# Cross-attention block with a binarized FFN on eight cores: x on its own queue, its turn ahead of the keys' product, the residual in f32r parts, narrower size sums

## The chip, the cores and the metric

One Trainium2 chip, all 8 cores. Each core takes one half (256 queries) of one of the 4 sequences and works alone. The metric is the device time of the slowest core, in microseconds.

## The reference

```python
x = x + xattn(layernorm(x), ctx, ctx, Wq, bq, Wk, bk, Wv, bv, Wo, bo)   # x: (4, 512, 256), 16 heads of 16
x = x + ffn(layernorm(x), w1, b1, w2, b2)                              # 256 -> 1024 -> 256
# xattn: scores = q k^T / 4, only where |query - key| <= 64, softmax over keys, then @ v, then @ Wo.T + bo
# ffn:   bw = mean(|w|, axis=1) * sign(w);  h = gelu(x @ bw1.T + b1);  out = h @ bw2.T + b2
# all float32
```

## The kernel before

A core holds 256 queries (two tiles of 128, `TT`) and 320 keys (`NK`: its own and 64 of the neighbouring half), all 256 channels as two chunks of 128 (`C`). Every loop is unrolled, and the order of each engine's work is written out by hand; engines meet at semaphores alone. An f32 matmul shows in the profile as two MATMUL instructions (two halves), an f32r matmul and a transpose as one.

*Loads.* SyncE issues all of them in one queue (L220 to L227): x, then `first` (ctx turned, and the first half of the key weights), `second` (first half of the query weights, small tables, the biases, and the first half of the value weights), `rest` (second halves of the key, query and value weights), `bo`, w1, w2, wo.

*Head.* TensorE runs `keep_busy(3)`: three f32 matmuls of 512 columns on ones, whose result nobody reads (L540, L635). Then the key's product for chunk 0 (L637, recorded at helper L543), then the transposes of the normalized x (L642), the query's product (L649), the first half of the value's product (L650), and the scores of chunk 0 (L652, recorded at L562 and L569). VectorE fills `ones`, `edge16` and half of the table `v_ones`, takes the statistics of x (L401, L403), GpSimd the inverse root (L241, L243), VectorE normalizes (L412). ScalarE adds the key bias (L354, recorded at L351), copies half of the turned x (L356), VectorE the other half (L471). Then VectorE builds three and GpSimd one of the four blocks of the block-diagonal keys `k_diag` (L418, L247), for which `scores` waits (L553, L554).

*Attention.* Four units of four heads, two per chunk. TensorE makes the scores in three banks for each unit, VectorE the maxima (L431, L441, L443), TensorE subtracts them (`shift`, L581), ScalarE takes exponentials (L340), TensorE multiplies with values and ones (`context`, L593), VectorE divides (L452, L456), TensorE turns the result (L617), ScalarE adds the value bias (L371, L375). `scores(1)` waits for q_t of chunk 1 (VectorE, L485) and the key blocks of chunk 1 (four on GpSimd, L309). The first half of the second value product stands ahead of `scores(1)`, the other half behind it.

*Projection.* x + bo (GpSimd, L306) is put into the output banks by an f32 matmul with the identity (L680), the output projection is added (L622): chunk 0 of both tiles, transposes of chunk 1 of both tiles, chunk 1 of both tiles. Both tiles' sums go through a second layernorm.

*Sizes of the weights.* The means of |w1| come from absolute values on VectorE (L488), a sum on GpSimd (`size1`, L321), and TensorE, which sums over partitions with ones: `total_size` (L629), eight matmuls of 256 equal columns of which one each is read; they stand behind the projection and ahead of the turn of the second normalized tile (L705). Then the FFN: hidden chunks (L719), Gelu on ScalarE (L388), parts hi and lo (L522, L191), second product (L734), last sum and store (L533, L230).

Of the kernel before, what the change touches and what calls it, by code (L numbers as in the profile page):

```python
# [5 lines left out]
ALU = mybir.AluOpType  # L6
ACT = mybir.ActivationFunctionType
AX = mybir.AxisListType
F32 = mybir.dt.float32
# [4 lines left out]
P = 128  # L14
# [23 lines left out]
LAST = 3  # L38
WARM = 3

# [16 lines left out]
C_BIAS = C_EDGE + 2 * KB  # L57
C_WV = C_BIAS + 4 * C + FC
C_END = C_WV + C * P
ROW = HALF + HU  # L60
# [17 lines left out]

def xattn_ffn_kernel(nc, x, ctx_wk, wq_tables, w_rest, wo_t, w1_t, w2_t, bo, out):
    with ExitStack() as ctx:  # L80
        def sb(name, shape, dt=F32):
            return ctx.enter_context(nc.sbuf_tensor(name, shape, dt))

        def sem(name):
            return ctx.enter_context(nc.semaphore(name))
# [12 lines left out]
        second = sb("second", [P, C_END])  # L98
        rest = sb("rest", [P, 3, C, P])
        wo = sb("wo", [P, C, D])  # L100
# [9 lines left out]
        bq, bk, bv, b2 = (second[:, C_BIAS + C * i:C_BIAS + C * (i + 1)] for i in range(4))  # L110
        b1 = second[:, C_BIAS + 4 * C:C_WV]
        wk1, wq1 = rest[:, 0, :, :], rest[:, 1, :, :]
        wv = (second[:, C_WV:C_END].rearrange("p (c n) -> p c n", c=C), rest[:, 2, :, :])
        head_mask = second[:, C_HEAD:C_HEAD + HU]
        delta = second[:, C_DELTA:C_DELTA + KB]
        ident = sb("ident", [P, P])
        quad_ones = sb("quad_ones", [P, P], F32R)
# [5 lines left out]

        x_in, x_bo = sb("x_in", [P, TT, D]), sb("x_bo", [P, TT, D])
        stats1, mv1, rstd1 = sb("stats1", [P, TT, 6]), sb("mv1", [P, TT, 2]), sb("rstd1", [P, TT])
        norm1, norm1_t = sb("norm1", [P, TT, D]), sb("norm1_t", [P, C, NQ])
# [16 lines left out]

        x_loaded, first_loaded, second_loaded, rest_loaded = (
            sem(n) for n in ("x_loaded", "first_loaded", "second_loaded", "rest_loaded"))
        w1_loaded, w2_loaded, bo_loaded, wo_loaded = (
# [14 lines left out]
        v_turned, v_ready, v_ready_dve = sem("v_turned"), sem("v_ready"), sem("v_ready_dve")  # L161
        x_bo_ready = sem("x_bo_ready")

# [54 lines left out]
        @block.sync  # L218
        def _(sp):
            sp.dma_start(x_in[:, :, :], x).then_inc(x_loaded, 16)  # L220
            sp.dma_start(first[:, :, :], ctx_wk).then_inc(first_loaded, 16)
            sp.dma_start(second[:, :], wq_tables).then_inc(second_loaded, 16)
            sp.dma_start(rest[:, :, :, :], w_rest).then_inc(rest_loaded, 16)
            sp.dma_start(bo_row[:, :], bo.partition_broadcast(P)).then_inc(bo_loaded, 16)
            sp.dma_start(w1[:, :, :], w1_t).then_inc(w1_loaded, 16)
            sp.dma_start(w2[:, :, :], w2_t).then_inc(w2_loaded, 16)
            sp.dma_start(wo[:, :, :], wo_t).then_inc(wo_loaded, 16)  # L227
            for c in range(C):
                sp.wait_ge(y_ready, c + 1)
                sp.dma_start(out[:, c, :], y[:, c, :]).then_inc(stored, 16)  # L230
            sp.wait_ge(stored, 16 * C)

        @block.gpsimd
        def _(pool):
# [16 lines left out]
            def values(m, heads):  # L251
                pool.wait_ge(v_turned, m + 1)
                for p in heads:
# [11 lines left out]
            pool.affine_select(ident[:, :], ones[:, :], [[-1, P]], ALU.is_equal, 0.0, base=0,  # L265
                               channel_multiplier=1).then_inc(ident_ready, 1)
            pool.wait_ge(ident_ready, 1)
            pool.wait_ge(quads_cleared, 1)
# [25 lines left out]
            key_block(0, HU - 1).then_inc(k_diag_pool, 1)  # L294
            pool.memset(v_ones[:, 2:UNITS, :, :], 0.0).then_inc(v_zeroed_pool, 1)
            pool.wait_ge(k_diag_pool, 1)
            pool.wait_ge(v_zeroed_pool, 1)
            pool.wait_ge(v_zeroed, 1)
# [32 lines left out]
        @block.scalar  # L331
        def _(act):
            act.wait_ge(ones_ready, 1)
            act.activation(act_slot[:, :], ones[:, 0:1], ACT.Exp)
# [14 lines left out]
            def add_bias(dst, src, bias, made, n, ready):  # L349
                act.wait_ge(made, n)  # L350
                act.activation(dst, src, ACT.Identity, bias=bias).then_inc(ready, 1)  # L351

            act.wait_ge(second_loaded, 16)
            add_bias(k_t[:, 0, :], bank[k_bank][:, 0:NK], bk[:, 0:1], k_made, 1, k_ready)  # L354
            act.wait_ge(norm1_turned, 1)
            act.activation(norm1_t[:, 0, :], bank[norm1_bank[0]][:, 0:NQ], ACT.Identity).then_inc(norm1_t_act, 1)  # L356
            add_bias(q_t[:, 0, :], bank[q_bank[0]][:, 0:NQ], bq[:, 0:1], q_made, 1, q0_ready)
# [39 lines left out]
        def _(dve):  # L397
# [65 lines left out]
            dve.memset(edge16[:, :], 0.0).then_inc(edges_zeroed, 1)  # L463
            dve.memset(v_ones[:, 0:2, :, :], 0.0).then_inc(v_zeroed, 1)
            dve.wait_ge(x_loaded, 16)
            for t in range(TT):
                statistics(x_in[:, t, :], stats1, mv1, rstd1, stats1_ready, t)
            for t in range(TT):
# [13 lines left out]
            unit_max(1)  # L482
            turn_values(0)
            dve.wait_ge(q_made, 2)
            dve.tensor_scalar(q_t[:, 1, :], bank[q_bank[1]][:, 0:NQ], bq[:, 1:2], None,  # L485
                              ALU.add).then_inc(q1_ready, 1)
            dve.wait_ge(w1_loaded, 16)
            dve.tensor_scalar(abs1[:, :, :].bitcast(U32), w1[:, :, :].bitcast(U32), 0x7FFFFFFF, None,  # L488
                              ALU.bitwise_and).then_inc(abs1_ready, 1)
            for u in (2, 3):  # L490
# [9 lines left out]
            dve.wait_ge(context_made, 2)  # L500
            divide(0, 0, TT)
            for t in range(TT):
                dve.wait_ge(context_made, 4 + t)
                divide(1, t, 1)
# [32 lines left out]
        def _(pe):  # L537
            def keep_busy(n):
                for _ in range(n):
                    pe.matmul(bank[spare_bank][:, :], ones[:, :], part(ones[:, :], [0, 4], [1, P]), start=True, stop=True)  # L540

# [72 lines left out]
            def turn_attention(m, t):  # L614
# [3 lines left out]
                if m == 1 or t == TT - 1:  # L618
                    ins.then_inc(attn_turned, 1)

            def attention_out(t, m):
                ins = pe.matmul(bank[proj_bank[t]][:, 0:D], attn[:, m, P * t:P * (t + 1)], wo[:, m, :],  # L622
                                start=False, stop=(m == C - 1), skip_group_check=True)
                if m == C - 1:
                    ins.then_inc(proj_made, 1)

            def total_size(size, b, n, made, last, width):

                ins = pe.matmul(bank[b][:, n:n + width], size[:, P * n:P * (n + 1)],  # L629
                                part(ones[:, :], [0, -(-width // P)], [1, min(width, P)]), start=True, stop=True)  # L630
                if n == last:
                    ins.then_inc(made, 1)

            pe.wait_ge(ones_ready, 1)
            keep_busy(WARM)  # L635
            pe.wait_ge(first_loaded, 16)
            project(bank[k_bank][:, 0:NK], wk0, ctx_in, k_made)  # L637
            pe.wait_ge(ident_ready, 1)
            for t in range(TT):
                pe.wait_ge(norm1_ready, t + 1)  # L640
                for c in range(C):
                    ins = pe.transpose(bank[norm1_bank[c]][:, P * t:P * (t + 1)],  # L642
                                       norm1[:, t, P * c:P * (c + 1)], ident[:, :])
                    if t == TT - 1:
                        ins.then_inc(norm1_turned, 1)
            pe.wait_ge(second_loaded, 16)
            pe.wait_ge(norm1_t_act, 1)
            pe.wait_ge(norm1_t_dve, 1)
            project(bank[q_bank[0]][:, 0:NQ], wq0, norm1_t, q_made)  # L649
            product(bank[v_bank][:, 0:NK], wv[0], ctx_in, 0)  # L650
            pe.wait_ge(q0_ready, 1)
# [8 lines left out]
            shift(1)  # L660
            pe.wait_ge(v_turned, 1)
            product(bank[v_bank][:, 0:NK], wv[1], ctx_in, 0)
            pe.wait_ge(q1_ready, 1)
            scores(1)
            product(bank[v_bank][:, 0:NK], wv[1], ctx_in, 1).then_inc(v_made, 1)
            shift(2)
# [10 lines left out]
            context(3)  # L677
            pe.wait_ge(x_bo_ready, 1)
            for t in range(TT):
                pe.matmul(bank[proj_bank[t]][:, 0:D], ident[:, :], x_bo[:, t, :], start=True, stop=False,  # L680
                          skip_group_check=True)
            pe.wait_ge(wo_loaded, 16)
            pe.wait_ge(attn_ready, 1)
            for t in range(TT):
                attention_out(t, 0)
            for t in range(TT):
                turn_attention(1, t)
            for t in range(TT):
# [3 lines left out]
            for n in range(FC):  # L692
                total_size(size1, alpha1_bank, n, alpha1_made, FC - 1, NQ)

# [128 lines left out]
```

## Time and profile before

| | us |
|---|---|
| median of 3 runs | 52.4 (52.34 to 52.77) |
| profiled execution, its own time | 52.35 |
| its span, slowest core | 50.6 |
| spans of all cores | 48.9 to 50.6 |
| TensorE busy (matmuls) | 44.3, 88% of the span |
| VectorE, ScalarE, GpSimd busy | 29.9, 22.3, 22.8 |

The time is measured around the program, the span runs from the first to the last instruction of the core in the profile. Starts are in us from the span's start. A matmul's row shows how long it is in flight, so rows of neighbours overlap; the pace of a run of matmuls is read from the chain, where each piece of time stands once.

### The profile page before, as it was taken

The page shows a single profiled execution, that of the slowest core. Times are in us where ns is not written, and L with a number is a line of the kernel's source. Part 1 is how long each engine was busy: PE and PEld are TensorE (multiplying, and loading weights), DVE is VectorE, ACT ScalarE, POOL GpSimd, SP SyncE. Part 2 cuts the span into 40 slices and gives each one's busy share as a digit, 9 for nine tenths or more (in the row PEclk, how much of TensorE's full clock was granted, in tenths as well). Part 3 has the DMA queues.
Part 4 walks back from the last instruction along what each step waited for, and adds up shares of the span by engine and source line. Part 5 has one row for each costly group of instructions (what it writes and reads, how often), then busy time and mean ns, then how long its engine had stood idle before and what let it go on. Part 6 is the DMA issues. An engine that isn't in the chain of part 4 may idle for free.

```text
span 50.6 us, 1092 instructions; the slowest of 8 cores (48.9 to 50.6 us)
## 1 busy us (share of the span) xinstructions
PE 44.3 (88%) x422; PEld 34.3 (68%) x422; DVE 29.9 (59%) x76; ACT 22.3 (44%) x42; POOL 22.8 (45%) x49
## 2 busy tenths in 40 slices
PE   1999998668999999978999999979999899999700
PEld 1525055628977859926878777848888899999500
DVE  2819601990799995799982305206770649997510
ACT  3800004230004889943669960057104999960000
POOL 5822704989300999897069900000995001450000
PEclk9999999999999999999999999999999999999999
DMA  0399997999998100000000000000000000000032
GB/s 0 79 275 108 249 309 199 180 318 291 317 395 316 66 0 13 0 0 0 0 0 19 0 0 0 0 0 13 0 6 0 0 0 0 0 0 0 0 129 79
DMA packets 1445, 4.25 MB, mean 84 GB/s; under 512 B 160, under 2 KB 544, under 8 KB 1184
## 3 DMA queue, kind: packets, MB, share of 16 engines
q1 hardware_dynamic: 1440, 4.19, 28.7%
q8 instruction: 3, 0.05, 0.4%
q14 instruction: 2, 0.02, 0.1%
HBM read 3.93 MB, written 0.26 MB: 83 GB/s over the span
## 4 chain that ended last, share of the span: by engine, by line
PE 83%; DVE 5%; issue 3%; ACT 2%; DVEq 0%; ACTq 0%
PE bank L543 13%; PE bank L593 13%; PE bank L540 11%; PE bank L562 9%; PE bank L719 8%; PE bank L629 7%; PE bank L734 7%; PE bank L581 5%; PE bank L622 4%; PE bank L680 2%; DVE part_max L431 2%; DVE y L533 2%; PE bank L569 1%; ACT k_t L351 1%; PE bank L617 1%
## 5 line engine op out<-in xcount | busy, mean ns | idle before, releaser
L431 DVE TRANSPOSE_TENSOR_REDUCE part_max<-bank 128x16 f32<-128x512 f32 (+2 forms) x12 | 6.3, 568 | 2.5 <-PE bank L569 2.5
L593 PE MATMUL bank<-v_ones,probs 128*64 128x68 f32 (+1 forms) x176 | 6.6, 229 | 0.0
L562 PEld LDWEIGHTS bank<-q_t,k_diag 64*128 64x128 f32 x80 | 5.5, 187 | 1.5 <-ACT q_t L351 1.1
L540 PE MATMUL bank<-ones 128*128 128x512 f32 x6 | 5.5, 1088 | 1.1 <-DVE ones L462 1.1
L340 ACT ACTIVATE probs<-bank 128x512 f32<-128x512 f32 (+2 forms) x12 | 5.1, 500 | 2.8 <-PE bank L581 2.8
L593 PEld LDWEIGHTS bank<-v_ones,probs 128*64 128x64 f32 (+1 forms) x176 | 5.4, 127 | 1.3 <-issue 0.6
L562 PE MATMUL bank<-q_t,k_diag 64*128 64x160 f32 (+4 forms) x80 | 5.7, 279 | 0.6 <-ACT q_t L351 0.6
L351 ACT ACTIVATE k_t<-bank,second 128x320 f32<-128x320 f32 x2 | 1.1, 528 | 11.0 <-PE bank L543 11.0
L196 POOL COPY v_ones<-v_t 32x320 f32<-32x320 f32 x6 | 3.6, 607 | 2.1 <-DVE v_t L425 1.9
L247 POOL TENSOR_SCALAR k_diag<-k_t,second 128x320 f32<-128x320 f32 x5 | 2.6, 533 | 4.0 <-ACT k_t L351 4.0
L388 ACT ACTIVATE hid<-bank,second,alpha 128x256 f32<-128x256 f32 x8 | 4.1, 568 | 0.5 <-PE bank L719 0.4
L345 ACT ACTIVATE sign<-w 128x1024 fp32r<-128x1024 f32 x4 | 4.2, 1062 | 0.0
L629 PE MATMUL bank<-ones,size 128*128 128x256 f32 (+1 forms) x20 | 4.1, 349 | 0.0
L540 PEld LDWEIGHTS bank<-ones 128*128 128x128 f32 x6 | 1.8, 328 | 3.2 <-issue 2.1
L241 POOL TENSOR_TENSOR rstd<-mv,eps 128x1 f32<-128x1 f32 x2 | 0.4, 189 | 7.9 <-DVE mv L403 7.9
L734 PE MATMUL bank<-hid_lo,sign 128*128 128x256 f32 x16 | 3.9, 280 | 0.0
L734 PE MATMUL bank<-hid_hi,sign 128*128 128x256 f32 x16 | 3.9, 281 | 0.0
L191 POOL TENSOR_TENSOR hid_lo<-hid,hid_hi 128x256 fp32r<-128x256 f32 x2 | 1.5, 736 | 5.3 <-DVE hid_hi L522 5.3
L629 PEld LDWEIGHTS bank<-ones,size 128*128 128x128 f32 x20 | 3.6, 190 | 0.4
L581 PE MATMUL bank<-max_diag,quad_ones 128*128 128x512 f32 (+1 forms) x12 | 3.3, 387 | 0.5 <-DVE max_diag L443 0.5
L191 DVE TENSOR_TENSOR hid_lo<-hid,hid_hi 128x256 fp32r<-128x256 f32 x6 | 3.4, 570 | 0.2
L719 PE MATMUL bank<-n_hi,sign 128*128 128x256 f32 x16 | 3.2, 292 | 0.1
(89 smaller groups left out, 87.3 us busy)
## 6 DMA issues: line engine op xcount, KB each, us to landing
w<-w_t SPq DMA_DIRECT2D x2, 1024.0 KB, 12.3
first<-ctx_wk SPq DMA_DIRECT2D x1, 448.0 KB, 5.4
rest<-w_rest SPq DMA_DIRECT2D x1, 384.0 KB, 6.7
second<-wq_tables SPq DMA_DIRECT2D x1, 314.0 KB, 5.9
x_in<-x SPq DMA_DIRECT2D x1, 256.0 KB, 3.0
wo<-wo_t SPq DMA_DIRECT2D x1, 256.0 KB, 13.2
y_out<-y SPq DMA_DIRECT2D x2, 128.0 KB, 1.8
bo_row<-bo SPq DMA_DIRECT2D x1, 128.0 KB, 9.0
```

The costliest lines, as they stand in the source:

```text
L191: return eng.tensor_tensor(lo, whole, hi.bitcast(F32), ALU.subtract)
L340: act.activation(probs[:, u, 2 * NQ * n + a:2 * NQ * n + b], score_bank(u, n)[:, a:b], ACT.Exp, scale=SCALE).then_inc(probs_ready, 1)
L345: act.activation(dst.rearrange("p a b -> p (a b)")[:, width * half:width * (half + 1)], w.rearrange("p a b -> p (a b)")[:, width * half:wi ...
L431: own.mark(dve.tensor_reduce(top[:, (2 * NQ * n + a) // KB:(2 * NQ * n + b) // KB], score_bank(u, n)[:, a:b].rearrange("p (a b) -> p a b", ...
L540: pe.matmul(bank[spare_bank][:, :], ones[:, :], part(ones[:, :], [0, 4], [1, P]), start=True, stop=True)
L543: return pe.matmul(to, w[:, c, :], src[:, c, :], start=(c == 0), stop=(c == C - 1))
L562: pe.matmul(score_bank(u, n)[:, at + KB * i0:at + KB * i1], k_diag[rows, m, j, :], q_t[rows, m, KB * i0:KB * i1], start=(k == 0), stop=Fal ...
L581: pe.matmul(to, quad_ones[:, :], top, start=False, stop=True, skip_group_check=True).then_inc(shifted, 1)
L593: return pe.matmul(to[q0 % P:q0 % P + width, at + ROW * side:at + ROW * (side + 1)], probs[:, u, slot + q0:slot + q0 + width], v_ones[:, u ...
L629: ins = pe.matmul(bank[b][:, n:n + width], size[:, P * n:P * (n + 1)], part(ones[:, :], [0, -(-width // P)], [1, min(width, P)]), start=Tr ...
L719: ins = pe.matmul(bank[hidden_bank[n % RING]][:, 0:NQ], sign1[:, c, P * n:P * (n + 1)], (n2_hi, n2_lo)[h][:, c, :], start=(h == 0 and c == 0),
L734: ins = pe.matmul(bank[ffn_bank[c]][:, 0:NQ], sign2[:, n, P * c:P * (c + 1)], (hid_hi, hid_lo)[h][:, n, :], start=(n == 0 and h == 0), sto ...
```

## The change

- x is issued from ScalarE's queue, ctx stays on SyncE and is first there. The first half of the value weights leaves `second` and becomes a load of its own behind it.
- GpSimd fills its half of `v_ones` behind the identity, ahead of its small tables, instead of behind its first key block. VectorE makes a copy of the identity as f32r ahead of the statistics of x.
- `keep_busy` runs widths 512, 512 and 256. The transposes of x stand ahead of the key's product, and ScalarE's copy of the turned x ahead of the key bias.
- VectorE turns the first values behind q_t of chunk 1. The absolute values of w1 go from there to behind the first divide. Both halves of the second value product stand behind `scores(1)`.
- VectorE splits x + bo into two f32r parts, `x_hi` and `x_lo` = (x + bo) - `x_hi`. TensorE adds both through the f32r identity. Residual, projection of chunk 0 and transposes of chunk 1 are interleaved by tile.
- `total_size` for w1 uses 128 columns in place of 256.

```diff
-WARM = 3
+WARM = (512, 512, 256)
...
-C_WV = C_BIAS + 4 * C + FC
-C_END = C_WV + C * P
+C_END = C_BIAS + 4 * C + FC
...
+        wv0, rest = sb("wv0", [P, C, P]), sb("rest", [P, 3, C, P])
...
+        wv = (wv0, rest[:, 2, :, :])
...
+        ident, ident_r = sb("ident", [P, P]), sb("ident_r", [P, P], F32R)
...
+        x_hi, x_lo = sb("x_hi", [P, TT, D], F32R), sb("x_lo", [P, TT, D], F32R)
...
         @block.sync
         def _(sp):
-            sp.dma_start(x_in[:, :, :], x).then_inc(x_loaded, 16)
             sp.dma_start(first[:, :, :], ctx_wk).then_inc(first_loaded, 16)
             sp.dma_start(second[:, :], wq_tables).then_inc(second_loaded, 16)
+            sp.dma_start(wv0[:, :, :], wv_t).then_inc(wv0_loaded, 16)
             sp.dma_start(rest[:, :, :, :], w_rest).then_inc(rest_loaded, 16)
...
             pool.affine_select(ident[:, :], ones[:, :], [[-1, P]], ALU.is_equal, 0.0, base=0,
                                channel_multiplier=1).then_inc(ident_ready, 1)
+            pool.memset(v_ones[:, 2:UNITS, :, :], 0.0).then_inc(v_zeroed_pool, 1)
+            pool.wait_ge(v_zeroed_pool, 1)
...
             key_block(0, HU - 1).then_inc(k_diag_pool, 1)
-            pool.memset(v_ones[:, 2:UNITS, :, :], 0.0).then_inc(v_zeroed_pool, 1)
             pool.wait_ge(k_diag_pool, 1)
-            pool.wait_ge(v_zeroed_pool, 1)
...
         @block.scalar
         def _(act):
+            act.dma_start(x_in[:, :, :], x).then_inc(x_loaded, 16)
             act.wait_ge(ones_ready, 1)
             act.activation(act_slot[:, :], ones[:, 0:1], ACT.Exp)
...
+            act.wait_ge(norm1_turned, 1)
+            act.activation(norm1_t[:, 0, :], bank[norm1_bank[0]][:, 0:NQ], ACT.Identity).then_inc(norm1_t_act, 1)
             act.wait_ge(second_loaded, 16)
             add_bias(k_t[:, 0, :], bank[k_bank][:, 0:NK], bk[:, 0:1], k_made, 1, k_ready)
-            act.wait_ge(norm1_turned, 1)
-            act.activation(norm1_t[:, 0, :], bank[norm1_bank[0]][:, 0:NQ], ACT.Identity).then_inc(norm1_t_act, 1)
...
             dve.memset(v_ones[:, 0:2, :, :], 0.0).then_inc(v_zeroed, 1)
+            dve.wait_ge(ident_ready, 1)
+            dve.tensor_copy(ident_r[:, :], ident[:, :]).then_inc(ident_r_ready, 1)
             dve.wait_ge(x_loaded, 16)
...
             unit_max(1)
-            turn_values(0)
             dve.wait_ge(q_made, 2)
             dve.tensor_scalar(q_t[:, 1, :], bank[q_bank[1]][:, 0:NQ], bq[:, 1:2], None,
                               ALU.add).then_inc(q1_ready, 1)
-            dve.wait_ge(w1_loaded, 16)
-            dve.tensor_scalar(abs1[:, :, :].bitcast(U32), w1[:, :, :].bitcast(U32), 0x7FFFFFFF, None,
-                              ALU.bitwise_and).then_inc(abs1_ready, 1)
+            turn_values(0)
...
             divide(0, 0, TT)
+            dve.wait_ge(x_bo_ready, 1)
+            own.mark(dve.tensor_copy(x_hi[:, :, :], x_bo[:, :, :]))
+            own.wait()
+            dve.tensor_tensor(x_lo[:, :, :], x_bo[:, :, :], x_hi[:, :, :].bitcast(F32),
+                              ALU.subtract).then_inc(x_split, 1)
+            dve.wait_ge(w1_loaded, 16)
+            dve.tensor_scalar(abs1[:, :, :].bitcast(U32), w1[:, :, :].bitcast(U32), 0x7FFFFFFF, None,
+                              ALU.bitwise_and).then_inc(abs1_ready, 1)
             for t in range(TT):
                 dve.wait_ge(context_made, 4 + t)
                 divide(1, t, 1)
...
-            def keep_busy(n):
-                for _ in range(n):
-                    pe.matmul(bank[spare_bank][:, :], ones[:, :], part(ones[:, :], [0, 4], [1, P]), start=True, stop=True)
+            def keep_busy(widths):
+                for n in widths:
+                    pe.matmul(bank[spare_bank][:, 0:n], ones[:, :], part(ones[:, :], [0, n // P], [1, P]),
+                              start=True, stop=True)
...
+            def residual(t):
+                for n, half in enumerate((x_hi, x_lo)):
+                    pe.matmul(bank[proj_bank[t]][:, 0:D], ident_r[:, :], half[:, t, :], start=(n == 0), stop=False,
+                              skip_group_check=True)
...
-                ins = pe.matmul(bank[b][:, n:n + width], size[:, P * n:P * (n + 1)],
-                                part(ones[:, :], [0, -(-width // P)], [1, min(width, P)]), start=True, stop=True)
+                ins = pe.matmul(bank[b][:, n:n + width], size[:, P * n:P * (n + 1)], ones[:, 0:width],
+                                start=True, stop=True)
...
             keep_busy(WARM)
-            pe.wait_ge(first_loaded, 16)
-            project(bank[k_bank][:, 0:NK], wk0, ctx_in, k_made)
             pe.wait_ge(ident_ready, 1)
             for t in range(TT):
...
+            pe.wait_ge(first_loaded, 16)
+            project(bank[k_bank][:, 0:NK], wk0, ctx_in, k_made)
             pe.wait_ge(second_loaded, 16)
...
             project(bank[q_bank[0]][:, 0:NQ], wq0, norm1_t, q_made)
+            pe.wait_ge(wv0_loaded, 16)
             product(bank[v_bank][:, 0:NK], wv[0], ctx_in, 0)
...
             shift(1)
-            pe.wait_ge(v_turned, 1)
-            product(bank[v_bank][:, 0:NK], wv[1], ctx_in, 0)
             pe.wait_ge(q1_ready, 1)
             scores(1)
-            product(bank[v_bank][:, 0:NK], wv[1], ctx_in, 1).then_inc(v_made, 1)
+            pe.wait_ge(v_turned, 1)
+            project(bank[v_bank][:, 0:NK], wv[1], ctx_in, v_made)
             shift(2)
...
-            pe.wait_ge(x_bo_ready, 1)
-            for t in range(TT):
-                pe.matmul(bank[proj_bank[t]][:, 0:D], ident[:, :], x_bo[:, t, :], start=True, stop=False,
-                          skip_group_check=True)
+            pe.wait_ge(x_split, 1)
+            pe.wait_ge(ident_r_ready, 1)
             pe.wait_ge(wo_loaded, 16)
             pe.wait_ge(attn_ready, 1)
-            for t in range(TT):
-                attention_out(t, 0)
-            for t in range(TT):
-                turn_attention(1, t)
+            residual(0)
+            attention_out(0, 0)
+            turn_attention(1, 0)
+            residual(1)
+            turn_attention(1, 1)
+            attention_out(1, 0)
             for t in range(TT):
                 pe.wait_ge(attn_ready, 2 + t)
                 attention_out(t, 1)
             pe.wait_ge(size1_ready, 1)
             for n in range(FC):
-                total_size(size1, alpha1_bank, n, alpha1_made, FC - 1, NQ)
+                total_size(size1, alpha1_bank, n, alpha1_made, FC - 1, P)
```

## Rows read from the trace of the kernel before

**Rows 1.** Spans and clocks of the cores: core, span, mean granted clock.
```profile
core 0: 50.6 us, clock 1.000
```

**Rows 2.** Core 0, the chain that ended last, in order: start, us, what.
```profile
6.64 1.62 PE bank L543 x4
...
11.56 1.21 PE bank L562 x16
...
14.51 1.81 PE bank L543 x6
...
31.40 1.06 PE bank L680 x4
...
33.89 1.13 PE bank L622 x4
35.02 3.45 PE bank L629 x16
38.47 0.22 PE bank L705 x2
...
39.48 2.14 PE bank L719 x16
...
44.90 2.38 PE bank L734 x20
```

**Rows 3.** Core 0, timeline of the head: start, us, engine, line, what.
```profile
0.79 1.28 ACT L334 ACT_TABLE_LOAD   x1 [0.79 <-PEq L810]
...
1.11 5.49 PE L540 MATMUL bank<-ones 128*128 128x512 f32 x6 [1.11 <-DVE ones L462]
...
2.33 0.58 POOL L277 MEMSET quad_ones<- 32x32 f32 x4
...
3.81 0.43 DVE L401 BATCH_NORM_STATS2 stats<-x_in 128x6 f32<-128x256 f32 x1 [1.05 <-DMA x_in<-x]
...
5.50 0.93 DVE L412 TENSOR_SCALAR norm<-x_in,mv,rstd 128x256 f32<-128x256 f32 x2 [0.33 <-POOL rstd L243]
...
8.35 0.53 ACT L351 ACTIVATE k_t<-bank,second 128x320 f32<-128x320 f32 x1 [6.06 <-PE bank L543]
...
9.07 2.39 DVE L418 TENSOR_SCALAR k_diag<-k_t,second 128x320 f32<-128x320 f32 x3
...
9.46 1.23 POOL L295 MEMSET v_ones<- 128x1360 f32 x1
```

**Rows 4.** DMA issues of core 0: operation, KB, us from issue to landing.
```profile
first<-ctx_wk SPq DMA_DIRECT2D x1, 448.0 KB, 5.4
...
second<-wq_tables SPq DMA_DIRECT2D x1, 314.0 KB, 5.9
x_in<-x SPq DMA_DIRECT2D x1, 256.0 KB, 3.0
```

**Rows 5.** Core 7, timeline of TensorE, the warm-up.
```profile
1.12 4.28 PE L540 MATMUL bank<-ones 128*128 128x512 f32 x6 [1.12 <-DVE ones L462]
```

**Rows 6.** Core 0, line L543: ns min/median/max of the key's product.
```profile
L543 PE MATMUL bank<-first x4: 432/432/799, 6.6 to 7.8; 128*128 128x320 f32 x4
```

**Rows 7.** Core 0, timeline around the second scores.
```profile
16.45 2.05 POOL L247 TENSOR_SCALAR k_diag<-k_t,second 128x320 f32<-128x320 f32 x4 [3.33 <-ACT k_t L351]
...
18.20 1.38 DVE L488 TENSOR_SCALAR abs<-w 128x2048 uint32<-128x2048 uint32 x1
...
18.80 1.21 PE L562 MATMUL bank<-q_t,k_diag 64*128 64x128 f32 x16
...
23.01 0.82 PE L581 MATMUL bank<-max_diag,quad_ones 128*128 128x512 f32 x3 [0.53 <-DVE max_diag L443]
```

**Rows 8.** Core 0, timeline from the last contexts to the second layernorm.
```profile
26.80 2.36 POOL L321 TENSOR_TENSOR size<-abs 128x1024 f32<-128x1024 f32 x1
...
30.57 0.21 DVE L452 RECIPROCAL inv<-bank 128x8 f32<-128x8 f32 x1 [2.21 <-PE bank L593]
...
36.28 0.99 DVE L412 TENSOR_SCALAR norm<-bank,mv,rstd 128x256 f32<-128x256 f32 x2 [0.29 <-POOL rstd L243]
```

More of the change, by code:

```diff
@@ L76, in on_pool, with xattn_ffn_kernel @@
     return sum(k in LO_ON_POOL for k in range(n + 1))
-def xattn_ffn_kernel(nc, x, ctx_wk, wq_tables, w_rest, wo_t, w1_t, w2_t, bo, out):
+def xattn_ffn_kernel(nc, x, ctx_wk, wq_tables, wv_t, w_rest, wo_t, w1_t, w2_t, bo, out):
     with ExitStack() as ctx:
@@ L98, in xattn_ffn_kernel @@
         second = sb("second", [P, C_END])
-        rest = sb("rest", [P, 3, C, P])
+        wv0, rest = sb("wv0", [P, C, P]), sb("rest", [P, 3, C, P])
         wo = sb("wo", [P, C, D])
@@ L110, in xattn_ffn_kernel @@
         bq, bk, bv, b2 = (second[:, C_BIAS + C * i:C_BIAS + C * (i + 1)] for i in range(4))
-        b1 = second[:, C_BIAS + 4 * C:C_WV]
+        b1 = second[:, C_BIAS + 4 * C:C_END]
         wk1, wq1 = rest[:, 0, :, :], rest[:, 1, :, :]
-        wv = (second[:, C_WV:C_END].rearrange("p (c n) -> p c n", c=C), rest[:, 2, :, :])
+        wv = (wv0, rest[:, 2, :, :])
         head_mask = second[:, C_HEAD:C_HEAD + HU]
         delta = second[:, C_DELTA:C_DELTA + KB]
-        ident = sb("ident", [P, P])
+        ident, ident_r = sb("ident", [P, P]), sb("ident_r", [P, P], F32R)
         quad_ones = sb("quad_ones", [P, P], F32R)
@@ L142, in xattn_ffn_kernel @@
         hid_hi, hid_lo = sb("hid_hi", [P, FC, NQ], F32R), sb("hid_lo", [P, FC, NQ], F32R)
-        x_loaded, first_loaded, second_loaded, rest_loaded = (
-            sem(n) for n in ("x_loaded", "first_loaded", "second_loaded", "rest_loaded"))
+        x_loaded, first_loaded, second_loaded, wv0_loaded, rest_loaded = (
+            sem(n) for n in ("x_loaded", "first_loaded", "second_loaded", "wv0_loaded", "rest_loaded"))
         w1_loaded, w2_loaded, bo_loaded, wo_loaded = (
@@ L161, in xattn_ffn_kernel @@
         v_turned, v_ready, v_ready_dve = sem("v_turned"), sem("v_ready"), sem("v_ready_dve")
-        x_bo_ready = sem("x_bo_ready")
+        x_bo_ready, x_split, ident_r_ready = sem("x_bo_ready"), sem("x_split"), sem("ident_r_ready")
         scored = [sem(f"scored{s}") for s in range(2)]
@@ L793 @@
         "wq_tables": np.ascontiguousarray(np.concatenate(
-            [wq[:, 0].reshape(P, C * P), tables, *biases, wv[:, 0].reshape(P, C * P)], axis=1)),
+            [wq[:, 0].reshape(P, C * P), tables, *biases], axis=1)),
+        "wv_t": np.ascontiguousarray(wv[:, 0]),
         "w_rest": np.ascontiguousarray(np.stack([wk[:, 1], wq[:, 1], wv[:, 1]], axis=1)),
```

## The prediction

> **What bounds the kernel now.** Start with the cores: the one that ends last has a span of 50.6 us [rows 1], and the page gives 48.9 for the first to end. Then the chain of work that ended last, on that core [rows 2]: TensorE holds nearly all of it, so what counts is where TensorE starts late, repeats work or runs filler. Four places show. (a) The head: x is used at 3.81, ctx with the first key weights only at 6.64, and the first scores start at 11.56 [rows 2, 3]. Just before that TensorE is idle: they wait for the three key blocks of VectorE, 9.07 + 2.39 = 11.46, which wait for k_t, 8.35 + 0.53 = 8.88, and that for the key's product of 6.64. (b) The second scores begin at 18.80 and the shift after them waits 0.53 us for the maxima [rows 7]. (c) x + bo takes 1.06 us of f32 matmuls, and TensorE then has a gap before the last projections at 33.89 [rows 2]. (d) The size sums take 3.45 us and stand ahead of the turn of the second normalized tile at 38.47, although VectorE had it ready at 36.28 + 0.99 = 37.27 [rows 2, 8].
>
> **Loads and queues.** Before, SyncE issues x and then ctx, and they land 3.0 and 5.4 us after their issues [rows 4]; used at 3.81 and 6.64, they were issued at 0.8 and 1.2. After, ScalarE issues x and SyncE ctx, both at 0.8. ScalarE's first table load is then behind the issue (1.28 us, from about 1.2 on) and is hidden: its first work is due after 7. Of ctx the 0.4 us of issue are gained, no more. x can be as early as now (3.8), or as late as both together: 704 KB landed by 6.6, and one issue earlier 6.2. The value half that leaves the second load is 128 KB of 314 KB and is needed only behind the first query product, where TensorE waits for scores anyway; as an own load it lands about where the whole second load does now (issued 0.4 to 0.5 behind ctx, 5.9 to landing, 7.6). Its issue takes the place in SyncE's queue that x leaves, so the five loads behind it are issued when they are now.
>
> For x I take 4.4, nearer to its own row than to the end of the pair: of the two transfers it is the smaller. The page "DMA: Bandwidth & Descriptors" of the Trainium skill, section "Issuing engines are not separate DMA queues", says that transfers from different engines end on the same 16 DMA engines and interleave, so that a second issuer saves only time of issue. By it x gains nothing and pays for its neighbour; no run yet shows two queues, and what it would do is the second rival below.
>
> **The head, step by step.** VectorE needs 5.50 + 0.93 - 3.81 = 2.62 us from x to both normalized tiles. Transposes now stand ahead of the key's product. With x at 4.4 tile 1 is normalized at 7.0 and turned at about 7.3 (two of 128 columns are left, 0.11 each with the clock up [rows 2], and the time until they are through). The key's product begins at 7.4 instead of 6.64. From there to the scores it was 11.56 - 6.64 = 4.92, of which about 0.3 was the first matmul's slowness (799 against 432 ns [rows 6]) and 0.2 VectorE's copy of norm_t between k_t and the key blocks, both gone: 4.45. Scores at 11.85, +0.3. At x = 3.8 it is -0.3, at x = 5.2, +1.1.
>
> The new copy of the identity (128 columns, about 0.2 us) and GpSimd's fill of the value table (1.23 [rows 3]) stand ahead of x. VectorE idles before x. GpSimd's small tables end at 2.33 + 0.58 = 2.91 and would now end at 4.14; its first root is due after the statistics of tile 0, past 3.81 + 0.43 = 4.24 [rows 3]: hidden. If the fills of VectorE and GpSimd, now side by side, slow each other by a whole length, 1.2 us comes on top, of which a later x covers half.
>
> **The clock.** The granted clock is written as 1.00 throughout, but durations show a lower level first: six matmuls of 512 columns take 5.49 us on core 0 and 4.28 on core 7 [rows 3, 5]: 0.9 us each on core 0, where the sums' 0.216 for 256 columns makes 0.43. So core 0 is still at 1.2 GHz when its key's product starts: the first takes 799 ns, the median is 432 [rows 6]. Its clock rose there, to 2.4, only after working without a pause from 1.11. With (512, 512, 256) the low-clock warm-up ends near 5.4, and then TensorE has nothing until x is normalized near 6.5. A core that has not risen by 5.4 may then do the key's product low: four halves of 0.27 become 0.53, +1.07, and two transposes +0.2: scores at 13.1 there, +1.5. Bound below 0 (it rises anyway). The program ends with its slowest core, so one late riser of eight is enough; rows of cores 0 and 7 show both kinds. The Trainium skill, "TensorE: Matmul & The Clock Gate", section "What's actually happening", says that the throttled state is the default and that activity releases it; by that a pause ahead of the release delays it, and the case is the one just priced. I take +1.0 for the whole head: 0.3 with the clock up, 1.5 on a late riser, nearer to the second because the slowest counts, less a little because x may be earlier than 4.4.
>
> **Second scores.** VectorE's turn of the values goes behind q_t, which comes 0.5 earlier. But GpSimd's key blocks end at 16.45 + 2.05 = 18.50 [rows 7]; scores begin there instead of 18.80, and the value product that stood between is moved to the pause before the shift: two halves more, 0.27 each, into the 0.53 of today. -0.3. The absolute values (18.20 + 1.38 = 19.58) leave for later; they ended before the first part of the second scores did (18.80 + 1.21 = 20.01), so their leaving gains nothing.
>
> **Residual.** Four f32 halves in 1.06, at the steady 0.216 of the sums 0.86, become four f32r matmuls of 0.119 (2.38/20 [rows 2]): -0.4. On VectorE come a copy and a subtraction of 512 columns, which the trace does not show; the nearest row is 256 columns with two scalars, 0.99/2 [rows 8], so between 0.5 and 1.0 each; I take 0.5 and 0.7, the copy being the simpler. With the absolute values (1.38) that is 2.6 from the end of the first divide, 30.57 - 2.21 = 28.36: until 30.95, against the next divide at 30.57 [rows 8], or until 31.75 by the upper ends. 0.4 late, but that transpose is only reached after residual and projection of tile 0, 31.40 - 0.3 + 0.24 + 0.43 = 31.8, and the divide ends at 31.2. Hidden by 0.5 us, and by the upper ends late by 0.3. The new order puts a projection of 0.43 us between the transposes and the copies of ScalarE, so the wait before 33.89 goes: -0.6 together with the reordering. The last projections begin at 33.89 - 0.3 - 0.4 - 0.6 = 32.6.
>
> **Size sums.** 16 halves of 3.45/16 = 0.216 become 128 columns wide. The transposes of 128 columns in the chain go at 0.22/2 = 0.11: 1.75 us, -1.7. GpSimd's size1 (2.36 us [rows 8]) now starts when the absolute values are done, 30.65 in the new time, and ends at 33.0; the sums are reached at 33.45. Not on the path by 0.4 us. What is late next is VectorE's normalization: 37.27 - 1.3 = 35.95, where the sums end at 35.2. Then turn, n_hi, and ScalarE's last sign ahead of the first Gelu, all as now, and without the 38.47 - 37.27 = 1.2 of waiting for TensorE: hidden begins near 36.85 against 39.48. So 1.3 of the 1.7 counts.
>
> **Sum.** 0.3 + 0.4 + 0.6 + 1.3 = 2.6 saved, +1.0 head: 50.6 - 1.6 = 49.0 span. The profiled execution took 52.35, 1.75 around its span, and stands at the median of 52.4: 50.75, say 50.7.
>
> **Rivals.** *Clock is no matter* (27%): all cores rise in time, or transposes keep it going. The head costs 0.1: 49.8. For: core 7 rose within its six matmuls [rows 5]. Against: core 0 did not.
> *x is late* (12%): it lands with ctx at 5.2 or later, or the table load goes ahead of its issue (0.79 + 1.28 [rows 3], x at 5.1). Head +1.1 for x and +1.2 for the clock: 52.35 - 2.6 + 2.3 = 52.05.
> *The sums don't gain* (5%): size1 waits for VectorE's absolute values and GpSimd, more than 0.4 us later than worked out; a delay of 1 us gives 51.3. That is also the case in which the change does not do what it says.
> *Slower* (6%): the clock stays low through the first scores. Place: 11.56 to 14.51 [rows 2], 2.95 us of TensorE at full clock; at half twice that. +1.5 head, +2.6 scores and what follows: 52.35 - 2.6 + 4.1 = 53.85, and with half of the stage low still 52.6. It decides from the point where the low level lasts past the start of the scores by more than some 1.5 us. For: idle before the scores on every core. Against: by then TensorE has 4 us of products almost without a pause.
>
> **Chances.** The forecast holds with 50%. Its own range is 50.0 to 51.5; for 8 in 10 I go down to the case without clock cost and up through the late x: 49.5 to 52.3. About 1% (0.5 us) is what a measurement of this kernel tells from no change. Faster by more than that, below 51.9: the forecast, the first and the third rival, and half of late x would make 0.88; 0.02 of it goes to the upper edge of the forecast, so 0.86. Within 1%: 0.08. Slower: 0.06.
>
> **What would show it.** Right: x lands after 4.0; four key halves at 0.53 us on the slowest core and 0.27 on another; first scores 1 us later than 11.56; last projections closed up to the transposes; sums at 0.11 each; hidden 2.6 us nearer to the first scores than the 39.48 - 11.56 = 27.9 of now. Wrong: x at 3.8 with the key's product at full clock everywhere (49.5), sums waiting for size1, or a second low stretch in the scores.

## The result, and the profile after

The changed kernel takes 53.47 us (53.18 to 53.59), the kernel before 52.48 in the same session: ratio 1.017, 95% interval 1.011 to 1.024. It is slower by 1.7%, where 50.7 was forecast with a range up to 52.3. (Where a median below lies far above the lowest run, some executions had cores at a lower clock; the lowest run is then given beside it.)

The cores of the profiled execution (53.18 us) come first: this time they lie far apart, and the mean granted clock is below 1 on five of them.

```profile
core 0: 48.6 us, clock 0.965
core 1: 51.3 us, clock 0.967
core 2: 51.5 us, clock 0.934
core 3: 48.6 us, clock 1.000
...
core 5: 51.2 us, clock 1.000
```

The chain of waits of the slowest, core 2 (start, us, what), answers to [rows 2]:

```profile
0.81 6.35 DMA x_in<-x
...
7.18 0.44 DVE stats L402
...
9.43 1.12 PE bank L654 x4
10.55 4.58 PE bank L552 x10
15.14 1.14 PE bank L571 x16
...
22.13 1.28 PE bank L571 x14
...
34.69 0.43 PE bank L632 x2
35.12 0.43 PE bank L636 x2
...
36.02 0.88 PE bank L636 x4
...
39.18 0.44 PE bank L719 x2
...
40.42 2.13 PE bank L733 x16
...
45.84 2.38 PE bank L748 x20
```

It begins with x, which landed at 7.16. First scores at 15.1 (timeline: 15.07) against 11.56: +3.5. From there to the end of the last sum, 49.26 - 15.07 = 34.2 against 48.32 - 11.56 = 36.8 of before: -2.6. Head and tail together make +0.9, and +1.0 was measured. So what stands behind the first scores did what was worked out, and the head lost more than all of it.

The DMA issues (operation, KB, us to landing) of core 2 and of core 3 answer to [rows 4]:

```profile
first<-ctx_wk SPq DMA_DIRECT2D x1, 448.0 KB, 6.2
...
x_in<-x ACTq DMA_DIRECT2D x1, 256.0 KB, 6.3
```

```profile
first<-ctx_wk SPq DMA_DIRECT2D x1, 448.0 KB, 3.9
x_in<-x ACTq DMA_DIRECT2D x1, 256.0 KB, 4.1
```

Both are issued at 0.81. On each of the eight cores x lands 0.1 to 0.2 us *behind* ctx: at 4.1 to 4.2 us after the issue on the two best, 6.2 to 6.6 on four. Before, x took 2.7 to 3.4 and only ctx had the wide spread, 3.9 to 5.6.

The clock line of the profile's page (40 slices, tenths of full speed) and the windows of core 2 (stretch, length, busy time of each engine, PEclk, DMA share, GB/s):

```profile
PEclk9999995555579999999999999999999999999999
```

```profile
5.00:7.00 2.00, 0.17 (x1) 0.00 (x0) 0.00 (x0) 0.00 (x0) 0.00 (x0) 1.00 0.75 205
9.00:10.50 1.50, 1.07 (x5) 0.93 (x6) 0.70 (x2) 0.12 (x1) 1.05 (x4) 0.50 0.76 213
10.50:15.00 4.50, 4.50 (x11) 2.88 (x9) 1.60 (x4) 1.26 (x3) 1.41 (x5) 0.54 0.99 323
```

From the end of the warm-up (1.12 + 4.05 = 5.17) until 9.43 TensorE does nothing; in this pause the granted clock falls from full (1.00 from 5 to 7 us) to half (0.50 from 9 to 10.5), 1.2 GHz, and it stays there through the key's and query's products. Line L552 of core 2 (ns min/median/max) shows it, where the medians at full clock are 432 and 379:

```profile
L552 PE MATMUL bank<-first x4: 741/741/741, 10.3 to 11.9; 128*128 128x320 f32 x4
...
L552 PE MATMUL bank<-norm_t,second x4: 634/634/634, 12.5 to 13.8; 128*128 128x256 f32 x4
```

A clock of 1.000 in the list of cores does not mean that a core was spared. Core 5 does its warm-up in 4.63 us; at half clock throughout it would take 5.49 x 5/6 = 4.58 (an estimate from core 0 of before [rows 3], five sixths of its columns). Then it does its key's product no faster than core 2:

```profile
1.12 4.63 PE L548 MATMUL bank<-ones 128*128 128x512 f32 x6 [1.12 <-DVE ones L463]
...
10.24 2.34 PE L552 MATMUL bank<-first 128*128 128x320 f32 x4
```

As on core 0 of before, the clock is written as 1.00 there although the durations are those of half clock. The key halves have a median of 741 ns on seven of the eight cores and 618 on core 0. So there are two kinds: on cores 0, 1, 2, 4 and 6, those below 1, the clock had risen and fell in the pause or soon behind it; cores 3, 5 and 7 show no fall and are slow from the warm-up on.

### The profile page after: what moved, and what is told of

It reads as the page before. It is cut to its first block, busy times and chain, and to the rows that moved or that the text cites. A ratio compares the mean times of both kernels' runs of the same rounds, so it can differ in the third digit from the quotient of the medians.

```text
span 51.5 us, 1098 instructions; the slowest of 8 cores (48.6 to 51.5 us)
## 1 busy us (share of the span) xinstructions
PE 42.9 (83%) x422; PEld 34.1 (66%) x422; DVE 29.8 (58%) x79; ACT 22.5 (44%) x42; POOL 22.3 (43%) x49
## 4 chain that ended last, share of the span: by engine, by line
PE 70%; DMA 12%; DVE 6%; POOL 3%; issue 2%; DVEq 0%; POOLq 0%
PE bank L552 17%; PE bank L602 13%; DMA x_in<-x 12%; PE bank L571 10%; PE bank L733 8%; PE bank L748 6%; PE bank L590 5%; PE bank L636 3%; POOL rstd L243 2%; PE bank L654 2%; DVE norm L413 2%; DVE stats L402 2%; DVE y L541 2%; PE bank L578 2%; PE bank L632 1%
## 5 line engine op out<-in xcount | busy, mean ns | idle before, releaser
L548 PE MATMUL bank<-ones 128*128 128x512 f32 (+1 forms) x6 | 4.0, 833 | 1.1 <-DVE ones L463 1.1
L654 PE MATMUL bank<-ident,norm 128*128 128x128 f32 x4 | 1.1, 436 | 4.3 <-DVE norm L413 4.3
L321 POOL TENSOR_TENSOR size<-abs 128x1024 f32<-128x1024 f32 x1 | 2.4, 2361 | 4.0 <-DVE abs L508 4.0
L196 POOL COPY v_ones<-v_t 32x320 f32<-32x320 f32 x6 | 2.8, 462 | 2.3 <-DVE v_t L426 2.2
L654 PEld LDWEIGHTS bank<-ident,norm 128*128 128x128 f32 x4 | 0.6, 203 | 4.8 <-issue 4.6
L402 DVE BATCH_NORM_STATS2 stats<-x_in 128x6 f32<-128x256 f32 x2 | 0.8, 410 | 4.3 <-DMA x_in<-x 4.3
```

The source lines that it names most:

```text
L548: pe.matmul(bank[spare_bank][:, 0:n], ones[:, :], part(ones[:, :], [0, n // P], [1, P]), start=True, stop=True)
```

## The experiments

Theory A: the loss is x landing late. Theory B: the loss is the clock. They are not exclusive, so the first four kernels separate them, and the head from the rest.

**1. x back on SyncE, all else as changed.**

```diff
+            sp.dma_start(x_in[:, :, :], x).then_inc(x_loaded, 16)
             sp.dma_start(first[:, :, :], ctx_wk).then_inc(first_loaded, 16)
...
-            act.dma_start(x_in[:, :, :], x).then_inc(x_loaded, 16)
```

> The changed kernel, with x issued again by SyncE ahead of ctx and all else kept. Theory A (most of the loss is x landing together with ctx on the cores where both are late, 7.2 us): x lands at 3.8 again, the key's product starts near 6.9 instead of 10.35, the first scores near 11.5, partly at the low clock; 53.5 - 3.5 = 50.0 us, +-0.5. Theory B (most of the loss is TensorE's clock): x earlier gives only its own 1 us, 52.3 us or more, and the key's product still runs with 0.53 us a half.

Lowest run 48.70, median 51.48 (to 53.17). In the profiled run of 48.70 x is used at 3.5 to 4.3 on all cores, the key's product starts at 6.5 to 7.3, the first scores at 9.7 to 10.6, on the latest core 4.5 us sooner than in the change. That is theory A's direction, and 1.3 us more than it expected, as here the key's product also runs at 432 ns: the early x took the clock's loss away as well. Five cores (0, 3, 4, 5, 7) leave the warm-up as slowly as core 5 above (4.61 to 4.64 us), but their pause before the transposes is 0.83 us or less, against 1.38 to 3.91 on the cores of the change with such a warm-up, and they do the key's product at full clock.

**2. Six warm-up matmuls, x still late.**

```diff
-WARM = (512, 512, 256)
+WARM = (512,) * 6
```

> The changed kernel with six warm-up matmuls of 512 columns instead of 512, 512, 256, so that TensorE has work until 8 to 9.5 us. Theory B (the pause lets the clock fall or stay low): the key's and query's products run at 0.27 and 0.21 us a half, the first scores start at about 13.2 instead of 15.07 where x lands at 7.2, 51.6 us. Theory A alone: x still lands at up to 7.2, the clock costs nothing that counts, 53.2 to 53.5 us.

51.80 us (lowest 51.58). x still lands at 7.24 on the slowest core, but its clock is 1.000, and its chain reads:

```profile
0.80 6.44 DMA x_in<-x
...
9.52 0.41 PE bank L654 x2
...
10.38 1.09 PE bank L552 x4
...
13.48 1.21 PE bank L571 x16
```

All eight cores do the key's product at full clock. From x to the first scores 6.2 us instead of 7.9: 1.7, and the time falls by 53.47 - 51.80 = 1.7 (1.5 by the ratios to the kernel before in each session, 1.017 and 0.989). That is the share of the clock; the 3 us between this and experiment 1 or 7 are the share of x.

**3. Head of before, everything else of the change.** Queue, warm-up, TensorE's and ScalarE's order and GpSimd's fill are put back (five edits, all of them lines of the diff undone).

> The head of the kernel before (x and ctx on SyncE, three warm-up matmuls, the key's product ahead of the transposes, ScalarE's order, GpSimd's fill behind its key block), with everything else of the change (own load of the value half, f32r identity, second scores, residual in parts, narrow sums). If the later parts give what their places say: 2.6 us less, 49.8 us, first scores at 11.5 as before. Rival (part of it was only absorbed by the late head): 50.5 to 51 us.

49.76 us (49.69 to 49.82), ratio 0.950, interval 0.947 to 0.953. The 2.6 us of the prediction's sum, to 0.1.

**4. The kernel before with x on ScalarE's queue alone.**

```diff
-            sp.dma_start(x_in[:, :, :], x).then_inc(x_loaded, 16)
...
+            act.dma_start(x_in[:, :, :], x).then_inc(x_loaded, 16)
             act.wait_ge(ones_ready, 1)
```

> The kernel before with x issued from ScalarE's queue and nothing else. If the second queue is what makes x late: x lands within 0.3 us of ctx, at up to 7.3 us, the query's product starts at 10.6 instead of 9.3, 53.2 to 54 us. Rival (x was late in the changed kernel for another reason): x at 3.8, 52.4 us.

Lowest 54.89, median 56.05: worse than either side expected. In the profiled run of 56.12 x landed 6.7 us after its issue on the slowest core, 0 (ctx 6.5), so the queue is enough to make x late, in the old order too. There TensorE does the key's product at 7.3, pauses, and its clock falls before the transposes: 0.933 over the span.

```profile
9.72 1.13 PE bank L642 x4
...
11.45 3.11 PE bank L543 x6
14.57 2.04 PE bank L562 x16
```

The first 16 score matmuls take 2.04 us, against 1.21 at [rows 2]: on this core it is the case that I had as the slower rival, a low clock into the first scores. The other seven end at 49.8 to 52.0, which by 56.12 - 54.4 = 1.7 around the span would be 53.7 us, as expected; core 5 had pauses as long (1.11 and 1.08 us before key's product and transposes, 0.88 and 1.06 on core 0) and kept its clock. What decides between the two is open. In each of the four runs one to three cores had a mean clock of 0.93 to 0.97.

**5. ctx issued only when x has landed.** This tells whether ScalarE's queue is slow by itself.

```diff
+            sp.wait_ge(x_loaded, 16)
             sp.dma_start(first[:, :, :], ctx_wk).then_inc(first_loaded, 16)
```

> The changed kernel, x still on ScalarE's queue, but SyncE issues ctx only when x has landed. If x is late because ctx runs beside it: x lands 2.7 to 3.4 us after its issue as on SyncE before, by 3.5 to 4.2, and ctx at 7 to 8; 51 to 52 us. Rival (ScalarE's queue or the table load behind the issue makes it slow by itself): x after 4.5 on some core, up to 7.

x lands 2.5 to 3.0 us after its issue on all eight cores, as fast as on SyncE before. Table load and queue cost nothing; what runs beside x does (with ctx all loads behind it in SyncE's queue waited too). Lowest run 49.66, median 51.0. In the profiled run, of 49.66, ctx is later and the key's product waits for it up to 1.33 us.

**6. Changed kernel with warm-up 3 x 512.**

```diff
-WARM = (512, 512, 256)
+WARM = (512, 512, 512)
```

> The changed kernel with three warm-up matmuls of 512 columns. If the clock falls in the pause before a late x, the warm-up of 0.4 to 0.85 us more hardly shortens it (from some 4 to 3.3 us): key's product still at 0.53 us a half on the late cores, 52.8 to 53.4 us. Rival (the shorter warm-up is what loses the clock): the product at 0.27, 51.8 us as with six.

53.30 us, ratio 1.019 (1.010 to 1.028), no better. On the slowest core of the profiled run the four key halves take 2.34 us as in the change. So the shorter warm-up did not cause the loss of the clock; the pause before the late x did. The one core that kept full clock, 3, is the one where x came soonest (4.5 us after its issue, pause 0.94).

**7. The same warm-up with x on SyncE** (edits 1 and 6 together).

> a1_x_sync with three warm-up matmuls of 512 columns: x and ctx on SyncE, transposes ahead of the key's product. If the order is worth something once x is early: the first scores near 10.5, 48.9 to 49.2 us, 0.2 us or so later than the best run of a1_x_sync, as the warm-up ends up to 0.85 us later. If the order costs: above b4_tail_fill, 49.3 us or more.

48.67 us (48.57 to 48.91), ratio 0.930, interval 0.925 to 0.935: the fastest of all, 3.8 us under before and 4.8 under the change. Its slowest core, by the chain of waits:

```profile
1.12 5.49 PE bank L548 x6
...
6.63 0.87 PE bank L654 x4
7.50 1.09 PE bank L552 x4
```

Here warm-up, transposes and key's product follow on each other; on other cores up to 0.94 us lie between warm-up and transposes, and all do the key's product at full clock. The lowest run is 48.57, against 48.70 with 256 columns less (experiment 1): the width of the warm-up is worth nothing here.

**8. GpSimd's fill alone, on the kernel before.** The profile of before has 2.39 us for VectorE's three key blocks [rows 3], the one after 1.18 (core 2, from 13.43); I had not foreseen that.

```diff
+            pool.memset(v_ones[:, 2:UNITS, :, :], 0.0).then_inc(v_zeroed_pool, 1)
+            pool.wait_ge(v_zeroed_pool, 1)
             pool.wait_ge(ident_ready, 1)
...
             key_block(0, HU - 1).then_inc(k_diag_pool, 1)
-            pool.memset(v_ones[:, 2:UNITS, :, :], 0.0).then_inc(v_zeroed_pool, 1)
             pool.wait_ge(k_diag_pool, 1)
-            pool.wait_ge(v_zeroed_pool, 1)
```

> The kernel before with one step of the change: GpSimd's fill of the value table ahead of its small tables instead of beside VectorE's key blocks. Theory F (the fill beside them is what makes VectorE's three key blocks take 2.39 us; in the changed kernel, without it, they take 1.17): key blocks 1.2 us, the first scores then wait for q_t, at 10.95 instead of 11.56 on the late cores, 51.8 us. Rival (the blocks are shorter for another reason, such as the copy of norm_t ahead of them): 2.39 us again, 52.4 us.

51.85 us, ratio 0.989 (0.985 to 0.993): 0.66 less. Line L418 before (core 0), and with the fill moved (core 1, where GpSimd's own key block, 9.15 to 9.69, still runs beside the first of VectorE's):

```profile
L418 DVE TENSOR_SCALAR k_diag<-k_t,second x3: 369/373/1803, 9.1 to 11.1; 128x320 f32<-128x320 f32 x3
```

```profile
L418 DVE TENSOR_SCALAR k_diag<-k_t,second x3: 370/371/628, 9.2 to 10.1; 128x320 f32<-128x320 f32 x3
```

Before, two blocks take 0.37 us and one 1.80: the block started at 9.07 ends at 10.87, 0.18 past the end of GpSimd's fill, 9.46 + 1.23 = 10.69 [rows 3]. One block had stood still for GpSimd's key block (8.98 to 9.52) and the whole fill. With the fill moved the first ends at 9.23 + 0.63 = 9.86, 0.17 past GpSimd's key block. The page "SBUF — State Buffer" of the Trainium skill, section "Who interferes with whom", says that VectorE in its two-port modes and GpSimd share a port pair that whoever issues first holds for its whole instruction, while the other waits. By that the wait ends with GpSimd's instruction; the trace agrees in both cases, if the key blocks run in such a mode, which no row says.

**9. Experiment 3 with the fill as changed.**

> b1_tail with the fill moved as in the change: the whole change but for the head's queue, warm-up and order. Theory F: 49.76 - 0.6 = 49.15 us. Rival: 49.75 us.

49.25 us (49.04 to 49.56), ratio 0.941: 0.5 under experiment 3. Again, for the two kernels beside it:

> b4_tail_fill once more, as the measure for the two kernels beside it: 49.25 us.

49.31 us.

**10. Sums at 256 columns.** `FC - 1, P)` becomes `FC - 1, NQ)` in 9.

> b4_tail_fill with the size sums of w1 at 256 columns again. If the sums stand in front of the turn of the second normalized tile: 16 halves of 0.216 instead of 0.11, TensorE ends them 1.7 us later, of which 0.35 was a wait for VectorE: +1.3, 50.5 us. Rival (they only fill TensorE's wait for the layernorm): 49.3 us.

50.43 us (lowest 50.35), +1.1. The sums stand in the chain at 3.45 us again, ahead of the turn:

```profile
33.12 3.45 PE bank L643 x16
36.58 0.22 PE bank L720 x2
```

**11. x + bo by an f32 matmul in 9,** order kept, VectorE's copy and subtraction left out.

```diff
-                for n, half in enumerate((x_hi, x_lo)):
-                    pe.matmul(bank[proj_bank[t]][:, 0:D], ident_r[:, :], half[:, t, :], start=(n == 0), stop=False,
-                              skip_group_check=True)
+                pe.matmul(bank[proj_bank[t]][:, 0:D], ident[:, :], x_bo[:, t, :], start=True, stop=False,
+                          skip_group_check=True)
```

> b4_tail_fill with x + bo added by one f32 matmul for each tile, as before, and without VectorE's copy and subtraction; the interleaved order is kept. If residual matmuls are on the path at their full length: 4 x 0.213 instead of 4 x 0.119, +0.4, 49.65 us. Rival (the interleaving hides them, VectorE's freed 1.1 us gives back): 49.25 us.

49.99 us, +0.7. In the chains of the slowest cores the second statistics start 0.39 us later (33.34 against 32.95), the length worked out. Another 0.4 comes from VectorE's first normalization, before which it idles 0.69 to 0.71 us instead of 0.29 (cores 1, 3, 4 and 5): it starts as the second of GpSimd's two roots ends, 34.15 + 1.07 = 35.22 on core 1, and otherwise soon after the first. Why is open.

## Why the prediction was wrong

**The step that failed** is "For x I take 4.4", and with it the upper end of the range. It put x near its own row because x is the smaller transfer, as if size decided which ends first; x ended behind its larger neighbour on all eight cores, at 7.16 on the slowest. The paragraph ahead of it had "as late as both together" and 6.2, which came from one core's time for the pair, and then neither was carried on: the sum's head used 4.4, the late rival 5.2, and the range ended at 52.3. With x at 6.2 and the clock low the prediction's own terms give 52.35 - 2.6 + 2.1 + 1.2 = 53.05. The page "DMA: Bandwidth & Descriptors" of the Trainium skill, section "Issuing engines are not separate DMA queues", says that transfers from different engines interleave on the same DMA engines; here x and ctx ended within 0.2 us of each other on eight of eight cores. I had given that 12%.

Of the head's +3.5 us, 3.35 is the landing (7.16 against 3.81). From x to the first scores it is 7.91 against 7.75, nearly the same, but this hides two terms: with the clock up it is 6.24 (experiment 2), so the new order and the moved fill gained 1.5 us, and the low clock took 1.7.

**The clock** was right as a mechanism and near in size: +1.27 by the working, 1.5 to 1.7 measured by experiment 2 with the query's product in it. The late riser of the prediction exists: cores 3, 5 and 7, of which core 5 starts its scores at 14.80, 0.27 before the slowest. On the slowest, core 2, the clock had risen before the warm-up ended and fell again, a case that the prediction did not have. Both hang on the length of the pause until x is there and not on the shorter warm-up (experiments 1, 2, 6 and 7), so the clock's price hung on the landing; the prediction had kept the two apart, but for its second rival.

**The slower rival** had the right sign and the wrong place: it put the price on the first scores, which ran at 1.14 us here, and not on the landing.

**The tail** held in sum: second scores, residual and reordering, and sums give 2.6 for 2.6 (experiment 3), and the hidden chunks begin 40.42 - 15.07 = 25.35 us behind the first scores, 2.6 less than the 27.9 of before. That the sum is met to 0.1 is in part luck. The narrow sums give 1.1 for 1.3 (10), the f32r parts 0.7 for 0.4 (11), two misses of opposite sign; second scores and reordering, 0.9 in the prediction, were not taken apart, and 2.6 - 1.1 - 0.7 leaves 0.8 for them. The splitting on VectorE was hidden as worked out: copy 0.42 and subtraction 0.69, for 0.5 and 0.7.

**Missed altogether:** GpSimd's fill. It was priced only where it went to (hidden, which holds), not where it came from: 1.2 us of VectorE's key blocks, 0.5 to 0.66 us of the time (8, 9). The head was worked out with 11.85 - 4.4 = 7.45 us from x to the scores at full clock, and experiments 1 and 2 show 6.2. In the changed kernel the low clock of core 2 hid this, as its scores waited for the query's and value's products. So with x early the forecast would have been too high: 49.8 stands there for a head without the clock's cost, and experiment 1 has 48.70.

**Not tried:** why ctx, and x with it, needs 4 us on some cores and 6 on others in one execution; and why x ends with ctx. By equal shares of the engines x would have been through when 2 x 256 = 512 of the 704 KB had moved. The trace has both loads in 128 pieces, 2 KB each for x and 3.5 KB for ctx, and taking turns piece by piece would end them together; that is an argument, and x in other pieces would test it. Nor does a run tell whether x needs the same queue or only a start 0.4 us ahead of ctx, as it had before.

## What to carry to other kernels

Here the small transfer that the first chain needs did best in front of its neighbour in one queue (2.6 to 3.5 us); on a second queue it ended with the neighbour (4.1 to 6.8). Price such a case by the end of the pair on the slowest core. Where TensorE waits for something uncertain, its clock is a second price on the same delay, so the two go into one case, not into two rivals with a chance each. When a step of GpSimd moves, price what ran beside it at the old place too: one instruction with a maximum of 1803 ns beside a median of 373 is the sign.

## What the runs showed of the hardware

- x of 256 KB alone on ScalarE's queue: 2.5 to 3.0 us from issue to landing (experiment 5). Beside 448 KB issued at the same moment (the change, experiments 2, 4 and 6): 4.1 to 6.8, on 31 of 32 cores 0.1 to 0.2 behind it, on core 4 of experiment 4 1.3 behind. Ahead of it in one queue (before, experiments 1 and 7): 2.6 to 3.5.
- The granted clock fell from full to half in a pause of TensorE of 4.3 us (5.17 to 9.43) and stayed there until near 15, through some 5 us of matmuls. On core 5 of the change it is written as 1.00 from 9.3 to 14.0, where the key halves take 741 ns against 432.
- A key block and a fill of 1360 columns on GpSimd held up one VectorE block of 320 columns from 0.37 to 1.80 us, the key block alone to 0.63; the same fill beside VectorE's own fill, from 1.55 and 1.57, left them at 1.23 and 1.19 us, as long as each takes in the kernel before.
